# Softmax sums of a transformer layer: four 32-column products for two key tiles in place of two 64-column products for each

**Trace summary.** One profiled execution on the slowest core, in us unless ns is written; L12 is line 12 of the kernel. 1 busy time (PEld: TensorE's weight loads), 2 busy tenths in 40 slices (PEclk: granted clock), 3 DMA queues, 4 the chain that ended last, 5 costly groups with the idle time before them and its releaser, 6 DMA issues.

```text
span 2104.4 us, 36671 instructions; the slowest of 8 cores (2098.4 to 2104.4 us)
## 1 busy us (share of the span) xinstructions
PE 1966.2 (93%) x13088; PEld 892.9 (42%) x13088; DVE 812.7 (39%) x1360; ACT 838.0 (40%) x1177; POOL 283.9 (13%) x270
## 2 busy tenths in 40 slices
PE   4899999998988989999889999999999999999999
PEld 2444444443444444443334444444444444444444
DVE  3345637436557573642556312112121211212211
ACT  1466676776735667678763211010110101011010
POOL 5121213103123121331322000000000000000000
PEclk9999999999999999999999999999999999999999
DMA  9610302101103030143973520201102020110201
GB/s 191 118 31 22 111 21 71 62 12 61 64 28 118 24 111 11 46 111 56 151 160 80 121 71 6 95 1 65 36 24 77 6 95 1 55 46 6 85 1 50
DMA packets 61948, 131.76 MB, mean 63 GB/s; under 512 B 6864, under 2 KB 23504, under 8 KB 61776
## 3 DMA queue, kind: packets, MB, share of 16 engines
q1 hardware_dynamic: 46512, 101.80, 14.9%
q0 software_dynamic: 15264, 27.62, 8.3%
HBM read 115.07 MB, written 41.94 MB: 75 GB/s over the span
## 4 chain that ended last, share of the span: by engine, by line
PE 82%; issue 5%; ACT 5%; DVE 4%; DMA 2%; POOL 1%; ACTq 0%; DVEq 0%; SPq 0%; POOLq 0%
PE p L404 18%; PE s L536 16%; PE p L557 16%; PE s L542 16%; PE s L481 6%; PE p L504 5%; PE p L509 4%; ACT pb L863 4%; DMA wv_s<-wv 1%; DVE small L568 1%; PE p L464 1%; DVE pb L741 1%; DVE yb L635 1%; DVE yb L666 1%; PE p L446 0%
## 5 line engine op out<-in xcount | busy, mean ns | idle before, releaser
L863 ACT ACTIVATE pb<-s,small 128x1024 bf16<-128x1024 f32 (+3 forms) x640 | 593.8, 984 | 232.2 <-PE s L481 231.3
L875 ACT ACTIVATE sg<-s 128x512 f32<-128x512 f32 x192 | 114.6, 597 | 833.3 <-PE s L536 833.2
L536 PE MATMUL s<-z2t,fw 128*128 128x512 bf16 x1536 | 362.9, 379 | 0.0
L542 PE MATMUL s<-z2t,fw 128*128 128x512 bf16 x1536 | 362.8, 379 | 0.0
L557 PE MATMUL p<-fw,hb 128*128 128x512 bf16 x1536 | 332.8, 379 | 0.0
L767 DVE TENSOR_TENSOR hb<-sg,s 128x512 bf16<-128x512 f32 x192 | 132.0, 688 | 495.7 <-PE s L542 476.7
L504 PE MATMUL p<-pb,vb 128*64 128x512 bf16 (+3 forms) x1280 | 226.3, 352 | 29.8 <-DVE pb L741 17.2
L481 PE MATMUL s<-qb,kb 64*128 64x512 bf16 (+3 forms) x1280 | 191.8, 352 | 41.8 <-ACT pb L863 36.7
L557 PEld LDWEIGHTS p<-fw,hb 128*128 128x128 bf16 x1536 | 150.3, 98 | 181.2
L542 PEld LDWEIGHTS s<-z2t,fw 128*128 128x128 bf16 x1536 | 150.3, 98 | 181.2
L536 PEld LDWEIGHTS s<-z2t,fw 128*128 128x128 bf16 x1536 | 149.7, 98 | 181.9 <-issue 2.5
(11 more groups left out here) (61 smaller groups left out, 1267.6 us busy)
## 6 DMA issues: line engine op xcount, KB each, us to landing
xr<-x SPq DMA_DIRECT2D x67, 512.0 KB, 3.9
x<-xr SPq DMA_DIRECT2D x32, 512.0 KB, 2.8
o<-xr SPq DMA_DIRECT2D x32, 512.0 KB, 2.7
xin<-x SPq DMA_DIRECT2D x29, 512.0 KB, 3.7
z<-z2b SPq DMA_DIRECT2D x32, 256.0 KB, 2.2
zi<-z SPq DMA_DIRECT2D x128, 64.0 KB, 3.2
fw<-wg POOLq DMA_DIRECT2D x24, 256.0 KB, 15.0
fw<-wu POOLq DMA_DIRECT2D x24, 256.0 KB, 17.4
```

The lines of the kernel that those rows point to most:

```text
L536: last = pe.matmul(gbank[hc % 2], wg[hc][:, 128 * dc:128 * dc + 128], z2t[c % 2][:, dc, :], start=(dc == 0), stop=(dc == 7))
L542: last = pe.matmul(ubank[hc % 2], wu[hc][:, 128 * dc:128 * dc + 128], z2t[c % 2][:, dc, :], start=(dc == 0), stop=(dc == 7))
L863: a.activation(pb[step % NPB][:, :, 0:w], spair[step % 2][:, :, 0:w], ACT.Exp, bias=bias[g % 2][:, pr:pr + 1], scale=0.125).then_inc(S.ex, 1)
L875: a.activation(sg[hc % 2][:], gbank[hc % 2], ACT.Silu, scale=1.0 / 127.0).then_inc(S.silu, 1)
```

**Old kernel.**

| | before |
|---|---|
| time, median of 3 runs | 2106.14 us |
| profiled execution: time, span of the slowest core | 2105.94 us, 2104.4 us |
| PE busy | 1966.2 us (93%) |
| ACT busy, DVE busy | 838.0 us, 812.7 us |
| L504 values: products, busy | 1280, 226.3 us |
| L509 sums: products, busy | 1280, 221.2 us |
| L481 scores: products, busy | 1280, 191.8 us |
| L863 exponentials: count, busy, idle before | 640, 593.8 us, 232.2 us |
| PE busy of 900 to 1000 us, ACT busy | 93.29 us, 80.61 us |

**Computes.**

```python
x = x + _L0_attn_ref(_layernorm(x), Wq, Wk, Wv, Wo, gamma, beta)
x = x + _L0_ffn_ref(_layernorm(x), w_gate, w_up, w_down)
# in the attention
scores = einsum('bhse,bhte->bhst', q, k)
attn = softmax(where(causal, scores / sqrt(64), -inf), axis=-1)
out = einsum('bhst,bhte->bhse', attn, v)      # then @ Wo, + x, layernorm
# in the FFN (hidden 3072, integer weights / 127)
h = silu(x @ wg.T) * (x @ wu.T);  return h @ wd.T
```

**Change tried.**

`values` keeps its two value products and loses the sums. A new function `sums` takes two steps at once with four products of 32 array columns: the odd step into rows 64 to 127 of `p5`, the even one into rows 0 to 63. At the end of a slot ScalarE copies the odd rows into a new tile `odds` in two pieces, VectorE adds them to the even rows in two pieces, and logarithm and exponential then run on 64 rows.

```diff
     def onesw(pr):
-        return cb[:, 295 - pr:359 - pr]
+        return cb[:, 295 - pr:327 - pr]
+    def odd_cols(g, k):
+        return slice(128 if k == 0 and ntiles(g) == 4 else 256 * k, 256 * k + 256)
...
-                for h in range(2):
-                    r = slice(64 * h, 64 * h + 64)
-                    last = pe.matmul(p5[r, off:off + w], onesw(pr), pb[t % NPB][:, h, 0:w],
-                                     start=(pr == 0 and tau == 0), stop=(pr == 7 and end),
-                                     tile_position=(0, 64 * h), skip_group_check=True)
-                last.then_inc(S.av, 1)
+            def sums(m):
+                for odd in (1, 0):
+                    t = 2 * m + odd
+                    g, pr, tau = TILE_OF[t]
+                    w, off = width(g, tau)
+                    for h in range(2):
+                        c = 64 * odd + 32 * h
+                        last = pe.matmul(p5[c:c + 32, off:off + w], onesw(pr), pb[t % NPB][:, h, 0:w],
+                                         start=(pr == 0 and tau == odd),
+                                         stop=(pr == 7 and tau >= ntiles(g) - 2),
+                                         tile_position=(0, c), skip_group_check=True)
+                last.then_inc(S.av, 2)
...
                     if step >= 2:
                         values(step - 2)
                         values(step - 1)
+                        sums(step // 2 - 1)
             for t in range(NSTEP - 2, NSTEP):
                 values(t)
+            sums(NDUO - 1)
... VectorE, at the start and at the end of a slot
+            v.memset(inv[64:128, :], 0.0).then_inc(S.iz, 1)
...
                         v.tensor_copy(an[:, aent(g, pr), :], p4[:]).then_inc(S.anc, 1)
+                        if pr == 7:
+                            if g == 0:
+                                v.wait_ge(S.iz, 1)
+                            for k, rows_k in enumerate((slice(64, 128), slice(0, 64))):
+                                cols = odd_cols(g, k)
+                                v.wait_ge(S.odd, 2 * g + k + 1)
+                                v.tensor_tensor(p5[0:64, cols], p5[0:64, cols],
+                                                odds[rows_k, cols.start - 256 * k:256],
+                                                ALU.add).then_inc(S.tot, 1)
... ScalarE, at the end of a slot
                     a.wait_ge(S.av, t + 1)
-                    a.activation(p5[:], p5[:], ACT.Ln).then_inc(S.sln, 1)
+                    for k, rows_k in enumerate((slice(64, 128), slice(0, 64))):
+                        cols = odd_cols(g, k)
+                        a.activation(odds[rows_k, cols.start - 256 * k:256], p5[64:128, cols],
+                                     ACT.Copy).then_inc(S.odd, 1)
+                    a.wait_ge(S.tot, 2 * (g + 1))
+                    a.activation(p5[0:64, :], p5[0:64, :], ACT.Ln).then_inc(S.sln, 1)
                     a.wait_ge(S.sln, g + 1)
...
-                    a.activation(inv[:], p5[:], ACT.Exp, scale=-1.0).then_inc(S.inv, 1)
+                    a.activation(inv[0:64, :], p5[0:64, :], ACT.Exp, scale=-1.0).then_inc(S.inv, 1)
... selection matrix of the inverse's rows
-        cbv[64 + pr, 424 + 128 * pr:488 + 128 * pr] = 1.0
+        cbv[32 + pr, 424 + 128 * pr:488 + 128 * pr] = 1.0
```

More of the change, by code:

```diff
@@ L59 @@
 SEMS = """d_cf d_gb d_cb d_ce d_xin d_xr0 d_xr1 d_xr2 d_x1s0 d_x1s1 d_x1s2 d_z2s d_wo d_zi0 d_zi1
-d_wd0 d_wd1 d_wd2 d_xf0 d_xf1 d_xf2 d_o0 d_o1 d_o2 ex sc av mk anc sln inv fmm fed fea sq bnd st1
+d_wd0 d_wd1 d_wd2 d_xf0 d_xf1 d_xf2 d_o0 d_o1 d_o2 ex sc av mk anc odd tot iz sln inv fmm fed fea sq bnd st1
 rln r1 zd st3 r3 xb vs vx st2 r2 z2d tev gmm umm silu hm dmm oadd""".split()
@@ L254, in build_program @@
     sqb = at("sqb", [128, 4, 512], BF16, 211968)
+    odds = at("odds", [128, 256], F32, 216064)
     cb = at("cb_s", [128, 1384], BF16, 217088)
```

**Forecast.** TensorE, busy nine tenths of the attention stage, was taken to set the time. 22 us gained by the sums less 10 us at the slots' ends gave 12 us net: 2094 us, 8 times in 10 between 2068 and 2108.

**Outcome.** The kernel needs nearly the same time, 0.35% more.

The changed kernel took 2113.89 us in the median against 2106.14 us, a ratio of 1.0035 (95% interval 1.0026 to 1.0044): slower, by about 7 us. The profiled execution took 2114.05 us (span of its slowest core 2112.5 us). Comparisons here leave out executions in which a die was disturbed.

A forecast was written before the change was run, and what follows sets the result against it.

The forecast's parts named there:

- 22 us gained by the four narrow products: Attention stage's sums: 55 us saved by four 32-column products, less 32 us for division changes, leaves 22 us.
- TensorE is busy nine tenths of the time, so what leaves its queue mostly leaves the end: Attention stage: time taken out of TensorE's queue was expected to come mostly off the kernel's end.
- The halved sums pay for a change of the array's division, 0.10 us a duo: From values to sums: one new division change costs 0.10 us in each of 320 duos, 32 us given back.
- The strongest opposite case: Gap at L452 not due to the division: full 55 us less 10 come off, 2061 us; chance 0.10 (faster by over 2%).
- The fold costs 1.2 us a slot, 10 us in all: Slot's end: two copies, a handover and two additions cost 1.2 us, 8 times, 10 us, nearly all on the path.

**Why the prediction was wrong.**

The forecast was 12 us faster, from 22 us gained by the four narrow products and 10 us lost at the slots' ends. Measured: 7 us slower. The main cause is that folding the odd rows into the even ones costs 15 us while the four products bring only 7 us. With the fold alone added to the kernel before, it took 2122.05 us (ratio 1.0071); with the four products and no fold, 2099.69 us (0.9967); together they make up the measured 1.0035. Of the 20 us between forecast and result, 15 lie in the gain and 5 in the fold.

- **TensorE is busy nine tenths of the time, so what leaves its queue mostly leaves the end: this step failed.** The four products alone brought 7 us of the 22 us that their start times promised, in part because ScalarE's exponentials set the length of many duos. In a stretch of the last slot full duos alternated between 2.39 and 2.59 us before; with the four products it is 2.29 and 2.59 us, and with half of the sums left out 2.17 and 2.60 us. In the unchanged ones the second pair of score products waits for ScalarE. Of the 192 full duos 61 kept their length, and all together gave back 9.9 us, not 21. In the same way about 55 us of TensorE's queue, taken out by leaving out half of the sums, gave only 24 us (2081.86 us), while TensorE waited 14 us more for the exponentials and 6 us more for the masks. With half of the exponentials left out the four products brought 12 to 14 us, and 23 full duos kept their length. So the exponentials hide 5 to 6 us of the missing 15. Another part, about 3 us by a run of its own (ratio 1.0013), can come from taking the sums at the end of a duo. The rest isn't settled.
- **The halved sums pay for a change of the array's division, 0.10 us a duo: right.** A full duo's way from values to scores went from 0.96 to 0.86 us, a narrow one's from 0.43 to 0.49 us, as forecast (0.11 saved, 0.05 lost). Leaving out half the sums in pairs of 64 columns gives 0.74 us for the same number of columns, and 18 us less in the whole kernel than the four products without the fold. The strongest opposite case, that the gap had another reason and the full 55 us would come, is refuted by this.
- **The fold costs 1.2 us a slot, 10 us in all: right in kind, the term was too small.** From ScalarE's first work on the sums to the next exponentials it measured 1.42 to 1.69 us more at each of seven slot ends (1.22 us became 2.91 us in the longest), 10.8 us together; the eighth end costs 0.2 us at most. The estimate took four half-size operations in a row; it left out that ScalarE stands idle 0.92 us for VectorE's additions. That the seven ends came near to 10 us is in part luck: each costs more than was estimated, and there is one fewer. The whole kernel lost 12.6 us in the mean over its cores and 15 us on the slowest. With it came a wait of TensorE for the inverse that the kernel before never had (6.3 us in all on one core of the changed kernel).
- **The clock was taken as given: an omission.** The slowest core of an execution had a mean granted clock of 0.986 (mean over 7 executions) against 0.991 to 0.993 before. Cores of the changed kernel whose clock was 0.991 to 0.993 took 2101.8 us in the mean, those of the kernel before 2102.5 us. So at the old clock the change is a draw, and the time is lost by the cores that spend more of the attention stage at 1.2 GHz: up to 51 us of it, where the kernel before had 20 to 27 us. This loss is not beside the 7 and the 15 us but in part inside them. Neither narrow products nor a fold are needed for a lower clock: with half of the sums left out it was 31 to 41 us at 1.2 GHz, with half of the exponentials left out 27 to 38 us. With the four products alone it was 27 to 31 us and with the fold alone 17 to 34 us. Why both together give up to 51 us on some cores is open.

The range, 2068 to 2108 us, ended 6 us too low. The failed step suffices for that: with 7 us gained and the fold at the forecast 10 us the sum is 2109 us.

**What to carry to other kernels.**

Where a neighbour engine is four fifths busy in the same loop, take off the sum only what the loop can shrink before that neighbour sets the pace; here less than half of TensorE's saving arrived. Price an epilogue that hands work from one engine to another and back by the whole interval until the next work of the loop starts, idle time included, and multiply it by how often it stands on the path. When products are packed more tightly, count each change between packings as well as the columns saved.

**What the runs showed of the hardware.**

- Four products of 32 columns start together and take 0.40 us, as one pair of 64 columns takes 0.38 us. But ahead of and behind them there is a gap: 0.31 to 0.33 us from start to start in place of 0.22 us.
- In one place of the changed kernel the granted clock fell to the lower level after 13 us in which TensorE had been busy 87%, hardly less than the 88% at which the kernel before kept the full clock. Eight cores with the same program differed from 0.985 to 0.993. Against a core at 0.993, cores at 0.985 took 7 to 10 us more of 2102 us.
